# Five homes for the residual rows, gathers in another order, and half of the next features transposed ahead of the normalized outputs

## The chip, the cores and the metric

The kernel runs on the 8 cores of one Trainium2 chip, all in one launch. Each core takes half of one of four sequences (2048 tokens of 1024 features). The metric is the device time in microseconds of the slowest core; less is better. The cores don't talk to each other.

## The reference, cut to what matters

```python
x = L0_attn_hidden_states                       # 4 x 4096 x 1024, f32
x = layernorm(x + attn(x))                      # linear attention, 16 heads
x = layernorm(x + ffn(x))                       # 1 of 8 experts for each sequence

def attn(x):
    q, k, v = x @ Wq.T, x @ Wk.T, x @ Wv.T      # q, k: 16 features a head, v: 64
    qf, kf = outer(norm(q)), outer(norm(k))     # 256 features a head
    # o_i = sum over j <= i of (qf_i . kf_j) v_j, divided by z_i = qf_i . cumsum(kf)_i
    return (o / (z + 1e-10)) @ Wo.T

def ffn(x):
    sel = argmax(softmax(gelu(x[:, -1] @ Wp1 + bp1) @ Wp2 + bp2))
    h = gelu(x @ W1[sel] + b1[sel])             # 1024 -> 2048
    return 0.3 * ((h @ W2[sel] + b2[sel]) @ Wo + bo)   # 2048 -> 1024 -> 1024
```

## The kernel before

Everything is written for raw engines: each engine has one instruction stream in a fixed order, and counters (semaphores) tie them together. A core works in chunks of 128 tokens, 16 of its own and 16 of the other half of its sequence. There are three stages.

1. Projection, 0 to about 208 us: 32 chunks are projected to k, q and v and added to the running state. For each own chunk `i` a copy of the state is kept in `pre[i]` (tensor `pre`, 16 x 1300 bf16 a partition).
2. Output stage, about 208 to 403 us: a loop of 16 iterations. Iteration `i` forms the attention outputs of chunk `i` in two halves (`output(i, 0)` and `output(i, 1)`, lines 498 to 509), computes the scores of chunk `i + 1`, transposes (`kq`, `qfT`, `oT`), and multiplies the normalized outputs of chunk `i - 1` by Wo (`wo`, line 527) in two halves.
3. Feed-forward, from about 403 us: four super-chunks of 512 tokens through W1 (line 646), W2 (line 671) and the last projection (line 683).

What happens around the change, in the output stage:

- TensorE transposes through two PSUM buffers in turn (`tb`). `T_ORDER` is the order in which the transposes use them; a transpose waits until ScalarE has copied out the one two places ahead. ScalarE copies them in the same order (lines 768, 774, 790).
- VectorE in iteration `i` first does `residual(i - 2)` (line 1087): it adds the product of `wo(i - 2)` to the residual rows of that chunk, in place. Then come the two divisions that normalize the outputs (lines 1073 to 1077), the features of chunk `i + 2` (line 994), and the statistics `var1(i - 2)` (lines 1093 to 1098). `output(i, 1)` uses the PSUM buffer that `residual(i - 2)` reads, so TensorE waits there until `residual(i - 2)` is done.
- ScalarE ends iteration `i` with `norm1(i - 3)` (line 802), which reads the residual rows of chunk `i - 3` and counts the semaphore `x1`.
- SyncE's DMA queue loads the residual rows (`xres`, 512 KB a chunk, line 336) into three homes `xr[i % 3]` of the tensor `xr`. The load of chunk `i` waits for `norm1(i - 3)`. Ahead of the load of chunk 8 stand the four DMA transposes of the first super-chunk (line 317) and ahead of that of chunk 6 the row of the output bias (line 329, 512 KB).
- GpSimd masks the scores and issues its own DMAs: the two gathers of W1 (line 249, end of iterations 4 and 6, 4 MB each at the source), the four gathers of W2 (line 256, parts 0, 1, 2, 3 at the end of iterations 9, 10, 11, 13, 2 MB each at the source) and the two halves of the last weight `wo2` (lines 287 and 288, iteration 14, 2 MB each). The W2 parts overwrite `pre`, and part `f` waits until the outputs of the chunks whose copies it overwrites are done.

Of the kernel before, what the change touches and what calls it, by code (L numbers as in the profile page):

```python
# [6 lines left out]
F32 = mybir.dt.float32  # L7
# [13 lines left out]
NO = 16  # L21
# [12 lines left out]
C_E8, C_ONE, C_N = 350, 358, 486  # L34


T_ORDER = [("kq", 0), ("qfT", 0), ("qfT", 1), ("rt", 0)]
T_ORDER += [("kq", 1), ("oT", 0), ("qfT", 2), ("qfT", 3), ("kq", 2), ("rt", 1)]
for _i in range(1, NO):
    T_ORDER += [("kq", _i + 2)] if _i + 2 < NO else []  # L40
    T_ORDER += [("rt", 2 * _i)] if _i <= 3 else []
    T_ORDER += [("oT", _i)]
    T_ORDER += [("qfT", 2 * _i + 2), ("qfT", 2 * _i + 3)] if _i + 1 < NO else []
    T_ORDER += [("rt", 2 * _i + 1)] if _i <= 2 else []
T_AT = {u: n for n, u in enumerate(T_ORDER)}
NT = len(T_ORDER)
# [29 lines left out]
def g_r(st, dt):  # L76
# [3 lines left out]
SEMS = ("iota setup cst wo wo2_0 wo2_1 qf_last one wkc wqc qk_ps v_ps st_ps sq var std cr v kf pre pre8 stot "  # L80
        "sfree qf8 eo eoz xlb t_ps t s_ps s p_ps p qf mask var1 std1 rstd1 x1 wp rt1 rt2 rt3 rt4 rt5 idx bias "
        "w2 g_ps g bo xb var2 std2 rstd2 y st0 st1 m0 wk0 wk1 wq0 wq1 wq2 wq3 wv0 wv1 wv2 wv3 "
        "x0 x1b x2 x3 x4 x5 xr0 xr1 xr2 w1 xt ph yh").split()


def build_nc():
    nc = bass.Bass("TRN2", target_bir_lowering=False)
    d = {}
# [10 lines left out]
    with ExitStack() as stack:  # L99
# [65 lines left out]
        att = [ATT[:, 2048 * i:2048 * (i + 1)] for i in range(2)]  # L165
        BO = WP[:, 16384:18432].bitcast(F32)
        xr = [XR[:, 1024 * i:1024 * (i + 1)] for i in range(3)]
        kT = [KQ[:, 896 * i:896 * i + 256] for i in range(2)]
        qeo = [KQ[:, 896 * i + 256:896 * i + 768] for i in range(2)]
        qf8T = [KQ[:, 896 * i + 768:896 * i + 896] for i in range(2)]  # L170
# [24 lines left out]
        def _(eng):  # L195
# [73 lines left out]
            for i in range(NO):  # L269
                if i + 1 < NO:  # L270
                    masks(i + 1, 0)
                    masks(i + 1, 2)
                if i + 3 < NO:
                    even_odd(i + 3)
                if i == 4:
                    eng.wait_ge(s["idx"], 1)
                    eng.indirect_dma_start(CF[:, C_B1:C_B1 + 16], None, d["b1"],
                                           bass.IndirectOffsetOnAxis(ap=idx[:, 24:25], axis=0)).then_inc(s["bias"], 16)
                    eng.indirect_dma_start(CF[:, C_B2:C_B2 + 8], None, d["b2"],
                                           bass.IndirectOffsetOnAxis(ap=idx[:, 24:25], axis=0)).then_inc(s["bias"], 16)  # L280
                if i in (4, 6):
                    load_w1((i - 4) // 2)
                if i in (9, 10, 11, 13):
                    load_w2((9, 10, 11, 13).index(i))
                if i == 14:
                    eng.wait_ge(s["t_ps"], T_AT["kq", 10] + 1)
                    eng.dma_start(WO2[:, 0:4096], d["wo2"][:, 0:4096]).then_inc(s["wo2_0"], 16)
                    eng.dma_start(WO2[:, 4096:8192], d["wo2"][:, 4096:8192]).then_inc(s["wo2_1"], 16)
            eng.wait_ge(s["bo"], 1)

            eng.wait_ge(s["t_ps"], T_AT["qfT", 2 * NO - 1] + 1)
# [8 lines left out]
        @blk.sync  # L300
        def _(eng):
            for j in range(2):
                eng.dma_start(wstage[0][:, 1024 * j:1024 * (j + 1)],
                              d["wk"][:, 1024 * j:1024 * (j + 1)]).then_inc(s["wk%d" % j], 16)

            eng.dma_start(CF[:, C_GB:C_GB + 58], d["cst"]).then_inc(s["cst"], 16)

            eng.wait_ge(s["v_ps"], 2)
            for j in range(4):
                eng.dma_start(wstage[1][:, 512 * j:512 * (j + 1)],  # L310
                              d["wq"][:, 512 * j:512 * (j + 1)]).then_inc(s["wq%d" % j], 16)
            eng.wait_ge(s["v_ps"], 4 * NO)
            eng.dma_start(WP1, d["wp1"]).then_inc(s["wp"], 16)
            def transposes(sc):

                for tc in range(4):
                    eng.dma_start_transpose(x1t3[:, :, 128 * tc:128 * (tc + 1)],  # L317
                                            vx[4 * sc + tc][:, 0:1024]).then_inc(s["xt"], 16)


            eng.wait_ge(s["t_ps"], T_AT["qfT", 1] + 1)
            for i in range(NO):
                if i == 2:

                    eng.wait_ge(s["t_ps"], T_AT["rt", 0] + 1)
                if i == 6:

                    eng.wait_ge(s["t_ps"], T_AT["rt", 5] + 1)
                    eng.dma_start(BO, d["bo"].broadcast_to([128, D])).then_inc(s["m0"], 16)
                if i >= 3:  # L330
                    eng.wait_ge(s["x1"], i - 2)
                if i == 8:

                    eng.wait_ge(s["t_ps"], T_AT["rt", 1] + 1)
                    transposes(0)
                eng.dma_start(xr[i % 3], d["xres"][128 * i:128 * (i + 1), :]).then_inc(s["xr%d" % (i % 3)], 16)

            def store(i):
                eng.wait_ge(s["y"], i + 1)
                if i < NO - 1:  # L340
                    eng.dma_start(out_h[128 * i:128 * (i + 1), :],
                                  YO[:, 1024 * (i % 2):1024 * (i % 2 + 1)]).then_inc(s["st%d" % (i % 2)], 16)
                    return
                eng.dma_start(out_h[128 * i:128 * (i + 1), 0:512], YO[:, 1024:1536]).then_inc(s["st1"], 16)
                eng.wait_ge(s["yh"], 1)
                eng.dma_start(out_h[128 * i:128 * (i + 1), 512:1024], YO[:, 1536:2048]).then_inc(s["st1"], 16)

            for sc in range(4):
                if sc < 3:

                    eng.wait_ge(s["x1"], 4 * sc + 8)
                    eng.wait_ge(s["g_ps"], g_h(sc, 15) + 1)
                    transposes(sc + 1)
                for i in range(4 * sc - 1 if sc > 0 else 0, 4 * sc + 3 if sc < 3 else NO):
                    store(i)
            eng.wait_ge(s["st0"], 8 * 16)
            eng.wait_ge(s["st1"], 9 * 16)

        @blk.tensor
        def _(eng):  # L360
# [244 lines left out]
            for i in range(NO):  # L605
                output(i, 0)
                if 0 < i < NO - 2:
                    kq(i + 2)
                output(i, 1)
                if i == 0:  # L610
                    kq(1)
                if i + 1 < NO:
                    scores(i + 1, 0)
                    scores(i + 1, 1)
                if i in (1, 2, 3):
                    router(2 * i)
                if i > 0:
                    wo(i - 1, 0)
                oT(i)
                if i + 1 < NO:  # L620
                    qfT(i + 1, 0)
                    scores(i + 1, 2)
                    scores(i + 1, 3)
                if i == 0:
                    router_out(0)
                    router_out(1)
                if i + 1 < NO:
                    qfT(i + 1, 1)
                if i == 0:
                    kq(2)  # L630
                if i in (0, 1, 2):
                    router(2 * i + 1)
                if i > 0:
                    wo(i - 1, 1)
# [55 lines left out]
        def _(eng):  # L690
# [107 lines left out]
            def norm1(i):  # L798

                o = 8 * (i % 2)  # L800
                eng.wait_ge(s["rstd1"], i + 1)
                eng.activation(vx[i][:, 0:1024], xr[i % 3], AF.Identity, bias=st[:, o + 4:o + 5],
                               scale=st[:, o + 3:o + 4]).then_inc(s["x1"], 1)

            def router(n):
# [27 lines left out]
            for i in range(NO):  # L833
                if i == 0:
                    kq(1)
                elif i + 2 < NO:
                    kq(i + 2)
                if i + 1 < NO:
                    scores(i + 1, 0)
                    scores(i + 1, 1)  # L840
                if i in (1, 2, 3):
                    router(2 * i)
                oT(i)
                if i + 1 < NO:
                    qfT(i + 1, 0)
                    scores(i + 1, 2)
                    scores(i + 1, 3)
                    qfT(i + 1, 1)
                if i == 0:
                    kq(2)  # L850
                if i in (0, 1, 2):
                    router(2 * i + 1)
                if i >= 3:
                    norm1(i - 3)
                if i >= 2:
                    std1(i - 2)
# [39 lines left out]
        def _(eng):  # L896
# [184 lines left out]
            def residual(i):  # L1081

                n = p_wo(i)
                y = xr[i % 3]
                eng.wait_ge(s["p_ps"], n + 1)
                eng.wait_ge(s["xr%d" % (i % 3)], 16 * (i // 3 + 1))
                eng.tensor_tensor(y, y, pp[n % 2][:], ALU.add).then_inc(s["p"], 1)  # L1087

            def var1(i):

                o = 8 * (i % 2)
                y = xr[i % 3]
                eng.bn_stats(st[:, 16:22], y[:, 0:512])
                eng.bn_stats(st[:, 22:28], y[:, 512:1024])
                eng.drain()
# [207 lines left out]
```

## Time and profile before

| what | value |
|---|---|
| median of the runs | 692.75 us (692.44 and 693.05) |
| the profiled execution | 693.05 us |
| span of its slowest core, core 6 | 691.5 us |
| spans of the eight cores | 672.5 to 691.5 us |
| TensorE busy on core 6 | 621.0 us (90%) |
| VectorE, ScalarE, GpSimd busy | 334.7, 305.4, 139.4 us |
| DMA, mean over the span | 69 GB/s |

The profiled execution is one of the two runs. Its time is 1.55 us above the span of its slowest core: what lies before the first and after the last instruction. Unless another core is named, a row is of core 6.

### The profile page before, as it was taken

The page shows a single profiled execution, that of the slowest core. Times are in us where ns is not written, and L with a number is a line of the kernel's source. Part 1 is how long each engine was busy: PE and PEld are TensorE (multiplying, and loading weights), DVE is VectorE, ACT ScalarE, POOL GpSimd, SP SyncE. Part 2 cuts the span into 40 slices and gives each one's busy share as a digit, 9 for nine tenths or more (in the row PEclk, how much of TensorE's full clock was granted, in tenths as well). Part 3 has the DMA queues.
Part 4 walks back from the last instruction along what each step waited for, and adds up shares of the span by engine and source line. Part 5 has one row for each costly group of instructions (what it writes and reads, how often), then busy time and mean ns, then how long its engine had stood idle before and what let it go on. Part 6 is the DMA issues. An engine that isn't in the chain of part 4 may idle for free.

```text
span 691.5 us, 12517 instructions; the slowest of 8 cores (672.5 to 691.5 us)
## 1 busy us (share of the span) xinstructions
PE 621.0 (90%) x4283; PEld 318.7 (46%) x4283; DVE 334.7 (48%) x774; ACT 305.4 (44%) x474; POOL 139.4 (20%) x185
## 2 busy tenths in 40 slices
PE   1899999999997987966787699999999999999995
PEld 0455555445555654533354444444444444444442
DVE  5377876989996457845676440006000600060006
ACT  0333336445566366744474546215322532253224
POOL 4001101212114234522443304002200220022000
PEclk9999999999996699988898999999999999999998
DMA  8952592312103000891954650302030203020003
GB/s 147 167 100 47 77 152 44 50 22 42 17 12 113 2 2 31 160 196 47 180 108 107 136 139 1 62 0 93 1 61 1 122 1 62 1 122 1 1 0 153
DMA packets 29550, 48.05 MB, mean 69 GB/s; under 512 B 18464, under 2 KB 18480, under 8 KB 28336
## 3 DMA queue, kind: packets, MB, share of 16 engines
q0 software_dynamic: 6544, 23.08, 19.9%
q1 hardware_dynamic: 22944, 24.15, 12.4%
q8 instruction: 37, 0.61, 0.4%
q14 instruction: 25, 0.20, 0.1%
HBM read 57.71 MB, written 8.39 MB: 96 GB/s over the span
## 4 chain that ended last, share of the span: by engine, by line
PE 73%; DMA 9%; DVE 6%; ACT 4%; issue 3%; DVEq 3%; SPq 1%; POOL 1%; ACTq 0%; POOLq 0%
PE p L671 16%; PE p L646 16%; PE p L403 13%; PE p L683 7%; DMA xr<-xres 7%; PE p L371 6%; PE p L527 5%; DMA wproj<-xo 2%; PE p L418 2%; DVE xr L1087 2%; ACT qfT L774 1%; PE p L479 1%; SPq L317 1%; PE p L421 1%; DVEq L961 1%
## 5 line engine op out<-in xcount | busy, mean ns | idle before, releaser
L1203 DVE SCALAR_TENSOR_TENSOR xr<-p,feat 128x1024 f32<-128x1024 f32 x8 | 9.8, 1224 | 216.8 <-PE p L683 216.8
L646 PE MATMUL p<-x1T,wproj 128*128 128x512 bf16 x512 | 111.5, 379 | 0.6 <-ACT wo_h L870 0.6
L671 PE MATMUL p<-wo_h,pre 128*128 128x512 bf16 x512 | 111.2, 379 | 0.0
L403 PE MATMUL p<-wproj 128*128 128x512 bf16 x480 | 109.0, 380 | 0.0
L646 PEld LDWEIGHTS p<-x1T,wproj 128*128 128x128 bf16 x512 | 50.0, 98 | 61.2 <-issue 1.1
L671 PEld LDWEIGHTS p<-wo_h,pre 128*128 128x128 bf16 x512 | 50.1, 98 | 60.4
L244 POOL TENSOR_SCALAR_AFFINE_SELECT att<-att 128x512 bf16<-128x512 bf16 x64 | 54.6, 876 | 112.3 <-ACT att L784 112.1
L403 PEld LDWEIGHTS p<-wproj 128*128 128x128 bf16 x480 | 47.0, 98 | 54.4 <-issue 1.3
L712 ACT CAST vx<-p 128x512 bf16<-128x512 f32 x64 | 37.2, 587 | 62.4 <-PE p L403 62.4
L870 ACT ACTIVATE wo_h<-p,cf 128x512 bf16<-128x512 f32 x64 | 42.8, 686 | 47.7 <-PE p L646 47.6
L879 ACT ACTIVATE xn<-p,cf 128x512 bf16<-128x512 f32 x32 | 22.0, 687 | 88.5 <-PE p L671 88.5
L994 DVE TENSOR_TENSOR feat<-xn 128x2048 bf16<-128x2048 bf16 x47 | 60.4, 1284 | 0.5 <-issue 0.5
L298 POOL TENSOR_TENSOR feat<-vx,wproj 128x1024 f32<-128x1024 bf16 x8 | 16.9, 2134 | 199.5 <-DVE st L1221 174.0
L683 PE MATMUL p<-xn 128*128 128x512 bf16 x256 | 55.9, 379 | 0.0
L371 PE MATMUL p<-wproj 128*128 128x256 bf16 (+1 forms) x256 | 49.0, 336 | 2.6 <-DVE att L962 2.6
L1087 DVE TENSOR_TENSOR xr<-xr,p 128x1024 f32<-128x1024 f32 x16 | 19.5, 1221 | 49.9 <-DMA xr<-xres 25.2
L683 PEld LDWEIGHTS p<-xn 128*128 128x128 bf16 x256 | 25.0, 98 | 30.2
L498 PE MATMUL p<-pre,qfT 128*128 128x65 bf16 x256 | 14.9, 206 | 26.1 <-DVE xr L1087 25.6
L784 ACT ACTIVATE att<-p 128x512 bf16<-128x512 f32 x64 | 35.3, 613 | 2.5 <-PE p L479 2.5
L527 PE MATMUL p<-wo_h,oT 128*128 128x512 bf16 x128 | 36.3, 435 | 0.0
L527 PE MATMUL p<-wo_h,xn 128*128 128x512 bf16 x128 | 35.8, 432 | 0.0
L768 ACT COPY kq<-p 128x896 bf16<-128x896 bf16 x16 | 14.5, 906 | 45.3 <-PE p L509 41.8
(187 smaller groups left out, 797.6 us busy)
## 6 DMA issues: line engine op xcount, KB each, us to landing
xr<-xres SPq DMA_DIRECT2D x16, 512.0 KB, 5.4
out<-qfT SPq DMA_DIRECT2D x15, 512.0 KB, 2.6
wproj<-xo POOLq DMA_DIRECT2D x16, 256.0 KB, 6.8
wproj<-xw POOLq DMA_DIRECT2D x16, 256.0 KB, 4.0
wproj<-wv POOLq DMA_DIRECT2D x4, 512.0 KB, 15.8
wo_h<-wo POOLq DMA_DIRECT2D x1, 2048.0 KB, 19.0
xn<-wo POOLq DMA_DIRECT2D x2, 1024.0 KB, 11.4
pre<-wk SPq DMA_DIRECT2D x2, 512.0 KB, 5.3
```

The costliest lines, as they stand in the source:

```text
L244: eng.affine_select(a4, a4, pattern=[[0, 4], [1, 128]], compare_op=ALU.is_ge, fill=0.0, base=0, channel_multiplier=-1).then_inc(s["mask"], 1)
L371: ins = eng.matmul(qkb[n % 2][:, c0:512], x[:, 128 * k:128 * (k + 1)], wqk3[:, k, c0:512], start=(k == 0), stop=(k == 7))
L403: ins = eng.matmul(vb[n % 3], x[:, 128 * k:128 * (k + 1)], wv3[:, k, 512 * w:512 * (w + 1)], start=(k == 0), stop=(k == 7))
L527: ins = eng.matmul(pp[n % 2][:, 512 * w:512 * (w + 1)], OT[i % 2][:, 128 * k:128 * (k + 1)], WO[:, 1024 * k + 512 * w:1024 * k + 512 * (w ...
L646: ins = eng.matmul(g, W1E[:, 2048 * k + 128 * ft:2048 * k + 128 * (ft + 1)], x1t3[:, k, :], start=(k == 0), stop=(k == 7))
L671: ins = eng.matmul(g, W2E[:, 1024 * f + 128 * dt:1024 * f + 128 * (dt + 1)], HSB[:, 512 * f:512 * (f + 1)], start=(f == 0), stop=(f == 15))
L683: ins = eng.matmul(pp[n % 2][:, 512 * w:512 * (w + 1)], RT[:, 512 * k + 128 * tc:512 * k + 128 * (tc + 1)], WO2[:, 1024 * k + 512 * w:1024 ...
L712: eng.copy(v3[:, 8 * w:8 * (w + 1), 0:64], vb[n % 3].rearrange("p (h c) -> p h c", c=64)).then_inc(s["v"], 1)
L784: eng.activation(att[i % 2][:, 512 * u:512 * (u + 1)], sb[n % 2], AF.Square, scale=0.25).then_inc(s["s"], 1)
L870: eng.activation(HSB[:, 512 * ft:512 * (ft + 1)], g, AF.Gelu, bias=CF[:, C_B1 + ft:C_B1 + ft + 1]).then_inc(s["g"], 1)
L994: return eng.tensor_tensor(dst.rearrange("p (h d i) -> p h d i", d=8, i=16), window(x, 0, [[24, 16], [0, 8], [1, 16]]), window(x, 0, [[24, ...
L1087: eng.tensor_tensor(y, y, pp[n % 2][:], ALU.add).then_inc(s["p"], 1)
```

## The change

- Homes: the residual rows get five homes instead of three. Two of them lie in `pre`, in the first 4096 columns, which hold the state copies of chunks 0 to 3. `RES` gives each chunk its home: chunks 0 to 9 go round all five, chunks 10 to 15 use the first three only. A load waits for `norm1` of the chunk that had the home before (for chunks 5 to 12 that is chunk `i - 5`, for 13 to 15 chunk `i - 3`). The first loads into the two new homes (chunks 3 and 4) wait for the outputs of chunks 1 and 3.
- Gathers: parts 1, 2, 3 of W2 are issued at the end of iterations 8, 10, 12; part 0, which lies on the new homes, at the end of iteration 13 and after `norm1(9)`. The halves of `wo2` are issued at the end of iterations 11 and 14, each with its own wait for a transpose of `kq`.
- The four DMA transposes of the first super-chunk stand behind the load of chunk 12 instead of ahead of that of chunk 8, and their wait for `rt 1` is gone.
- Transposes: from iteration 1 on, `qfT(i + 1, 0)` stands ahead of `oT(i)`, on TensorE and on ScalarE. Iteration 0 keeps its order.

```diff
+RES = [0, 1, 2, 3, 4, 0, 1, 2, 3, 4, 0, 1, 2, 0, 1, 2]
+RES_USE = [RES[:_i].count(RES[_i]) for _i in range(NO)]
+RES_PREV = [max([_j for _j in range(_i) if RES[_j] == RES[_i]], default=-1) for _i in range(NO)]
...
     T_ORDER += [("rt", 2 * _i)] if _i <= 3 else []
+    T_ORDER += [("qfT", 2 * _i + 2)] if _i + 1 < NO else []
     T_ORDER += [("oT", _i)]
-    T_ORDER += [("qfT", 2 * _i + 2), ("qfT", 2 * _i + 3)] if _i + 1 < NO else []
+    T_ORDER += [("qfT", 2 * _i + 3)] if _i + 1 < NO else []
...
+        res = xr + [PRE[:, 2048 * i:2048 * (i + 1)].bitcast(F32) for i in range(2)]
...
-                if i in (9, 10, 11, 13):
-                    load_w2((9, 10, 11, 13).index(i))
-                if i == 14:
-                    eng.wait_ge(s["t_ps"], T_AT["kq", 10] + 1)
-                    eng.dma_start(WO2[:, 0:4096], d["wo2"][:, 0:4096]).then_inc(s["wo2_0"], 16)
-                    eng.dma_start(WO2[:, 4096:8192], d["wo2"][:, 4096:8192]).then_inc(s["wo2_1"], 16)
+                if i in (8, 10, 12):
+                    load_w2(i // 2 - 3)
+                if i == 13:
+                    eng.wait_ge(s["x1"], max(_j for _j in range(NO) if RES[_j] >= 3) + 1)
+                    load_w2(0)
+                if i in (11, 14):
+                    eng.wait_ge(s["t_ps"], T_AT["kq", 7 if i == 11 else NO - 1] + 1)
+                    k = (i - 11) // 3
+                    eng.dma_start(WO2[:, 4096 * k:4096 * (k + 1)],
+                                  d["wo2"][:, 4096 * k:4096 * (k + 1)]).then_inc(s["wo2_%d" % k], 16)
...
-                if i >= 3:
-                    eng.wait_ge(s["x1"], i - 2)
-                if i == 8:
-                    eng.wait_ge(s["t_ps"], T_AT["rt", 1] + 1)
+                if i in (3, 4):
+                    eng.wait_ge(s["p_ps"], p_o(1 if i == 3 else 3, 1) + 1)
+                elif RES_PREV[i] >= 0:
+                    eng.wait_ge(s["x1"], RES_PREV[i] + 1)
+                eng.dma_start(res[RES[i]], d["xres"][128 * i:128 * (i + 1), :]).then_inc(s["xr%d" % RES[i]], 16)
+                if i == 12:
                     transposes(0)
-                eng.dma_start(xr[i % 3], d["xres"][128 * i:128 * (i + 1), :]).then_inc(s["xr%d" % (i % 3)], 16)
...
                 if i > 0:
                     wo(i - 1, 0)
+                if i > 0 and i + 1 < NO:
+                    qfT(i + 1, 0)
                 oT(i)
+                if i == 0:
+                    qfT(1, 0)
                 if i + 1 < NO:
-                    qfT(i + 1, 0)
                     scores(i + 1, 2)
                     scores(i + 1, 3)
```

`residual`, `var1` and `norm1` read `res[RES[i]]` instead of `xr[i % 3]`, and ScalarE's order changes as TensorE's does.

## Rows read from the trace of the kernel before

**Rows 1.** Spans and granted TensorE clocks of three of the eight cores.

```profile
core 0: 683.0 us, clock 0.954
...
core 6: 691.5 us, clock 0.949
core 7: 672.5 us, clock 0.966
```

**Rows 2.** The page: the chain that ended last, shares by line.

```profile
PE p L671 16%; PE p L646 16%; PE p L403 13%; PE p L683 7%; DMA xr<-xres 7%; PE p L371 6%; PE p L527 5%; DMA wproj<-xo 2%; PE p L418 2%; DVE xr L1087 2%; ACT qfT L774 1%; PE p L479 1%; SPq L317 1%; PE p L421 1%; DVEq L961 1%
```

**Rows 3.** The residual's line: what it waited for, who waited for it (us, times).

```profile
  DMA xr<-xres: 25.2, 6
...
  PE p L498: 25.6, 14
```

**Rows 4.** Timeline of PE: start us, duration us, line, operation, idle before.

```profile
283.93 0.42 PE L498 MATMUL p<-pre,qfT 128*128 128x65 bf16 x8
...
287.00 1.90 PE L527 MATMUL p<-wo_h,xn 128*128 128x512 bf16 x8
...
290.75 0.61 PE L469 MATMUL p<-ident,feat 128*128 128x128 bf16 x8 [0.64 <-ACT oT L790]
...
292.92 0.42 PE L498 MATMUL p<-pre,qfT 128*128 128x65 bf16 x8
...
299.00 0.60 PE L498 MATMUL p<-pre,qfT 128*128 128x65 bf16 x8 [4.57 <-DVE xr L1087]
...
300.96 3.50 PE L527 MATMUL p<-wo_h,oT 128*128 128x512 bf16 x8
...
372.70 0.60 PE L498 MATMUL p<-pre,qfT 128*128 128x65 bf16 x8 [3.56 <-DVE xr L1087]
...
391.68 0.42 PE L498 MATMUL p<-pre,qfT 128*128 128x65 bf16 x8
...
396.48 0.60 PE L498 MATMUL p<-pre,qfT 128*128 128x65 bf16 x8 [3.80 <-DVE xr L1087]
...
402.67 3.62 PE L646 MATMUL p<-x1T,wproj 128*128 128x512 bf16 x16
```

**Rows 5.** Timeline of DVE, two residuals in a row.

```profile
275.27 1.22 DVE L1087 TENSOR_TENSOR xr<-xr,p 128x1024 f32<-128x1024 f32 x1 [1.99 <-PE p L527]
...
284.27 1.22 DVE L1087 TENSOR_TENSOR xr<-xr,p 128x1024 f32<-128x1024 f32 x1
```

**Rows 6.** Timeline of PE on core 0.

```profile
283.51 0.61 PE L517 MATMUL p<-ident,osb 128*128 128x128 bf16 x8 [2.34 <-DVE osb L1077]
...
287.70 0.42 PE L498 MATMUL p<-pre,qfT 128*128 128x65 bf16 x8
...
384.43 0.42 PE L498 MATMUL p<-pre,qfT 128*128 128x65 bf16 x8
...
394.11 3.19 PE L646 MATMUL p<-x1T,wproj 128*128 128x512 bf16 x14
```

**Rows 7.** DMA of the residual rows: landing times of all 16 loads.

```profile
DMA to landing us min/median/max: 3.4/5.4/19.4
```

**Rows 8.** The chain in order of time: start us, us, what.

```profile
294.51 19.39 DMA xr<-xres
...
384.27 10.64 DMA xr<-xres
```

**Rows 9.** Timeline of the SyncE queue: the four transposes.

```profile
326.90 7.14 SPq L317 DMA_TRANSPOSE x1T<-vx  x4
```

**Rows 10.** Windows: busy us of PE, PEld, DVE, ACT, POOL; clock, DMA share, GB/s.

```profile
276.00:315.00 39.00, 26.92 (x280) 15.96 (x278) 23.13 (x52) 21.71 (x32) 15.89 (x22) 0.91 0.87 177
327.00:345.00 18.00, 13.04 (x121) 7.26 (x122) 11.83 (x26) 8.92 (x13) 6.88 (x9) 0.82 0.95 177
351.00:375.00 24.00, 18.42 (x205) 11.27 (x206) 17.52 (x41) 14.95 (x22) 9.45 (x14) 0.95 0.70 154
384.00:411.00 27.00, 22.07 (x165) 11.64 (x166) 13.11 (x31) 11.35 (x16) 3.69 (x7) 0.94 0.77 176
```

More of the change, by code:

```diff
@@ L82 @@
         "w2 g_ps g bo xb var2 std2 rstd2 y st0 st1 m0 wk0 wk1 wq0 wq1 wq2 wq3 wv0 wv1 wv2 wv3 "
-        "x0 x1b x2 x3 x4 x5 xr0 xr1 xr2 w1 xt ph yh").split()
+        "x0 x1b x2 x3 x4 x5 xr0 xr1 xr2 xr3 xr4 w1 xt ph yh").split()
 def build_nc():
@@ L801, in norm1 @@
                 eng.wait_ge(s["rstd1"], i + 1)
-                eng.activation(vx[i][:, 0:1024], xr[i % 3], AF.Identity, bias=st[:, o + 4:o + 5],
+                eng.activation(vx[i][:, 0:1024], res[RES[i]], AF.Identity, bias=st[:, o + 4:o + 5],
                                scale=st[:, o + 3:o + 4]).then_inc(s["x1"], 1)
@@ L842, in _ @@
                     router(2 * i)
+                if i > 0 and i + 1 < NO:
+                    qfT(i + 1, 0)
                 oT(i)
+                if i == 0:
+                    qfT(1, 0)
                 if i + 1 < NO:
-                    qfT(i + 1, 0)
                     scores(i + 1, 2)
@@ L1083, in residual @@
                 n = p_wo(i)
-                y = xr[i % 3]
+                y = res[RES[i]]
                 eng.wait_ge(s["p_ps"], n + 1)
-                eng.wait_ge(s["xr%d" % (i % 3)], 16 * (i // 3 + 1))
+                eng.wait_ge(s["xr%d" % RES[i]], 16 * (RES_USE[i] + 1))
                 eng.tensor_tensor(y, y, pp[n % 2][:], ALU.add).then_inc(s["p"], 1)
@@ L1091, in var1 @@
                 o = 8 * (i % 2)
-                y = xr[i % 3]
+                y = res[RES[i]]
                 eng.bn_stats(st[:, 16:22], y[:, 0:512])
```

## The prediction, as it was put on record

> **What bounds the kernel now.** I read the spans of the cores first. They lie 19 us apart, from 672.5 us on core 7 to 691.5 us on core 6 [rows 1], although all cores run the same program on equal amounts of data. Only the slowest counts, so what matters is the worst core's bad luck, not the mean. The chain that ended last says where that luck lies: matmuls hold most of it, and among them stand 7% for the loads of the residual rows, some 45 us of waiting for DMA [rows 2]. The residual's own line gives the cost to the engines: VectorE sat idle for 25.2 us in six waits for those loads, and TensorE for 25.6 us behind the residual [rows 3].
>
> Next I followed TensorE through the output stage. An iteration that nothing disturbs takes 9.0 us: output starts at 283.93 and again at 292.92. The next output half then waits 4.57 us for the residual, and there are five such waits above 3.5 us, the last two of 3.56 and 3.80 us [rows 4]. A wait costs more than its length: before it the eight matmuls of a Wo half took 1.90 us, behind it 3.50 us [rows 4], with the granted clock at the lower of its two levels (1.2 instead of 2.4 GHz) for a few us; in the windows with such stalls the mean clock is 0.82 to 0.95 [rows 10].
>
> What makes 9.0 us the floor: VectorE's residuals start at 275.27 and 284.27, and before the second VectorE was not idle [rows 5]. So VectorE has some 9 us of work in an iteration and sets the pace, and TensorE waits a little (0.64 us for ScalarE's copy in one place [rows 4]). When the stalls go, the stage runs at 9.0 us an iteration and not faster.
>
> **Five homes.** Before, the load of chunk i starts when norm1(i-3) is done, at the end of iteration i, and residual(i) needs it at the start of iteration i+2: one iteration of 9.0 us of lead. Quiet loads land in 3.4 us, the median takes 5.4, the worst 19.4 [rows 7]. The worst was issued at 294.51, beside a gather of W1; one issued at 384.27 beside a W2 part took 10.64 us [rows 8]. Both are above 9, so TensorE stalled. With five homes the loads of chunks 5 to 12 start two iterations earlier and have 27 us of lead, more than 19.4. Chunks 3 and 4 come earlier still. I cost these waits at nothing. Chunk 13 again has one iteration of lead, and stands beside a W2 part (part 0 now, part 3 before) at the same place. So this stall stays. Loads 14 and 15 are not waited for by an output half.
>
> The sum, by core, from the start of output 6 on, since the first iterations are left as they are. Core 6: 283.93 + 9 iterations x 9.0 = 364.9 for the start of output 15. Its last stretch, 391.68 to 402.67, is 10.99 us with the stall of chunk 13 in it [rows 4]. That gives 375.9 for the first W1 matmul instead of 402.67: 26.8 us less. Core 0: 287.70 + 81.0 = 368.7, plus its last stretch of 384.43 to 394.11 = 9.68, gives 378.4 instead of 394.11: 15.7 us less [rows 6]. The rest of the kernel is the feed-forward, with no change. New spans: 691.5 - 26.8 = 664.7 for core 6, and 683.0 - 15.7 = 667.3 for core 0 [rows 1]. Core 0 is now the slowest of the two, because of a late start into iteration 6 that the change does not touch (2.34 us of waiting for VectorE at 283.51 [rows 6], which the load in question did not cause). With the 1.55 us around the span this is 668.9 us. The profiled execution is 0.3 us above the median of the two runs, which I neglect.
>
> **The gathers.** I checked that the DMA engines can do the same work in less time. Share times length over the four busy windows: 0.87 x 39 + 0.95 x 18 + 0.70 x 24 + 0.77 x 27 = 88.6 us of all 16 engines [rows 10]. From 279 us, when the first gather of W1 goes out, to 378 us there are 99 us, and the last wo2 half isn't needed before the last projection, far behind. So throughput does not bind, but it comes near. From the end of iteration 10 one big transfer is issued in every iteration: part 2, first half of wo2, part 3, part 0, second half of wo2. Before there were gaps between them (no gather in iteration 12). My estimate of one such transfer alone is 6 us of all engines: the 16.8 us of the window at 351 to 375, less three residual loads at about 1.5 us, are two parts of W2. With that, iterations 10 to 13 bring four transfers (24 us), the transposes (7 us, the time that SyncE's queue took over them [rows 9]) and two loads (3 us): 34 us in 36. The load of chunk 13 meets a backlog of 0 to 3 us that it did not meet before. I take 1 us. Bounds: nothing, and a landing as late as the worst seen (19.4 instead of 10.6 us: 8.8 us more). I take a value near the lower end since the row of 384.27 is the same load beside the same kind of gather. W2 is needed 32 us behind the first W1 matmul at the earliest (16 blocks of eight matmuls for W1 and 2 for Wo, each block half of the 3.62 us that two take [rows 4]), and wo2 later: no wait there.
>
> **The queues.** On SyncE's queue the transposes no longer hold up chunk 8 (7.14 us [rows 9]) and the load of chunk 13 behind them waits for norm1(10) three iterations later anyway. They are due at the first W1 matmul, some 40 us after their issue. The new wait of GpSimd for norm1(9) at the end of iteration 13 was met an iteration earlier, so the masks behind it don't wait. The new waits of the loads of chunks 3 and 4 for outputs 1 and 3 queue only loads that have over 20 us. All at nothing, each covered by at least one iteration of 9 us.
>
> **The transposes.** Half a `qfT` is 0.6 us of TensorE [rows 4], moved ahead of `oT`. Before, ScalarE copied `oT` first and TensorE waited 0.64 us for that copy before the second `qfT` half. Now it waits for the copy of the first `qfT` half, which is as long and starts at the same point. So the bubble stays. The move pays only where `oT` has to wait for VectorE, 2.34 us at 283.51 on core 0 [rows 6], and there by the 0.6 us of the transposes at most. The outputs are copied 1 us later and used an iteration later. Bounds: -0.6 us for each such place, 0 otherwise; I take 0.
>
> Sum: 668.9 + 1 = 670 us, 3.3% below 692.75.
>
> **Rule and row.** The load issued at 294.51 took 19.39 us beside a 4 MB gather, the one at 384.27 took 10.64 us beside a 2 MB part [rows 8]: landing follows the size of the gather issued just ahead. The Trainium skill, DMA: Bandwidth & Descriptors, section Queues, rings and completion order, has each DMA engine go round its queues packet by packet, by which a load would share with the gather in progress and not wait out a backlog; that gives the 670 us. The same section has the semaphore increment land only after every earlier write of that engine across its queues, which speaks against this change, since it packs the gathers closer; where it decides, the time is that of the first rival. The trace shows landings of both kinds (5.4 in the median, 19.4 at worst [rows 7]).
>
> **The rivals.**
> - The stall only moves (18%). The load of chunk 13 waits for the gathers queued ahead of it, part 3, part 0 and the rest of the transposes, and lands 19.4 us after its issue instead of about 10.6. The price is 8.8 us and the slow clock behind it, 1.6 us for one Wo half (3.50 - 1.90 [rows 4]). Time: 669 + 10.4 = 679 us, with 675 to 686 for its case. For it: the 34 us of work in 36. Against: a short load has got through beside a W1 gather, as the median of 5.4 shows.
> - No stall at all and the core 0 delay gone (8%). If chunk 13 comes in time and the late start on core 0 does not come back, core 6's own sum without its 3.80 us wait and 1.6 us of clock holds: 664.7 + 1.55 - 5.4 = 661 us.
> - The homes don't free what they should (5%): the waits put down to the loads turn into waits for Wo products at the lower clock, and only half of core 6's 26.8 us comes back: 679 to 688 us. VectorE's idle time names the load, which speaks against it.
> - Slower (3%). The first W1 matmul waits for the four transposes of the first super-chunk. Now they are issued around 333 us beside part 2 and the first half of wo2, in one queue. If each landed only after 19.4 us (the worst load), and one behind the other, the last would land at 333 + 78 = 411 us, 33 us behind 378: 670 + 33 = 703 us. It decides from the point where a transpose needs more than (378 - 333) / 4 = 11 us; in quiet the four took 7.14 us together.
>
> **How the numbers follow.** The forecast case (one stall left, 664 to 675) has 66%, the rivals 18, 8, 5 and 3. The range that leaves out no more than 2 in 10 reaches from 662 to 681. Faster by over 2% means below 678.9, about what a measurement of this kernel can tell from no change. That is the forecast, the 661 case and half of the first rival: 83%. Within 2%: the rest of the first and third rival, 14%. Slower: 3%.
>
> **What would show it.** The residual's line should wait for DMA at most once or twice, by under 6 us. Starts of output 6 to 15 should lie 9.0 us apart on all cores, the last one late by the stall of chunk 13. The cores' spans should lie closer together than 19 us. The 0.64 us bubble should stand before the second `qfT` half, now released by the copy of the first. The first W1 matmul should come at 376 to 380 us on each slow core. I am wrong if VectorE or ScalarE shows new idle time in iterations 10 to 14, or if the transposes or W2 arrive late.

## The result and the profile after

The changed kernel takes 708.8 us in the median of 13 runs (695.95 to 720.54), the kernel before 689.6 us in 12 (686.53 to 693.16). By the medians it is 2.8% slower, where 670 us had been forecast. The ratio is 1.0164, with a 95% interval of 1.0109 to 1.0219: slower, though by this measure not surely by 2%. All ratios leave out runs in which one die looks disturbed: here only the 3 shortest of the 13 runs stay, since a core that meets the trouble described below looks like that too, and e1_plain, e7_serial, e8_best, e12_three_homes and e14_part2_late lose one run each, of 706 to 763 us, with all four cores of one die long.

The cores of the profiled execution (709.3 us), as in [rows 1]:

```profile
core 0: 665.7 us, clock 0.966
core 1: 707.8 us, clock 0.937
core 2: 669.2 us, clock 0.963
core 3: 664.2 us, clock 0.971
core 4: 664.0 us, clock 0.968
core 5: 659.6 us, clock 0.974
core 6: 660.0 us, clock 0.973
core 7: 704.7 us, clock 0.946
```

Six cores lie at 659.6 to 669.2 us, where the forecast had put all eight. Two lie 35 to 39 us above the highest of these. Over the 13 runs, 44 of 104 core spans are over 680 us, at least two in each run and not always the same cores. The time is that of the slowest of eight, so each of the 13 runs has it.

The page's chain, which answers to [rows 2], has a newcomer: line 330, the DMA transposes on SyncE's queue.

```profile
PE p L688 16%; PE p L663 15%; PE p L417 13%; PE p L700 7%; SPq L330 7%; PE p L385 6%; PE p L541 4%; DMA xr<-xres 3%; DMA wproj<-xo 2%; PE p L432 2%; DVE xr L1107 1%; DVEq L1115 1%; PE p L435 1%; DVEq L981 1%; PE p L483 1%
```

What the residual's line waited for, on core 1 (us, times), to compare with [rows 3]:

```profile
  DMA xr<-xres: 41.8, 1
```

And on core 0:

```profile
  DMA xr<-xres: 4.4, 1
```

The five to seven waits for the loads that the cores had before have become one, on every core. On core 0 it is short; on core 1 this single wait is longer than the six of core 6 before together. TensorE on core 0, as in [rows 4] and [rows 6]:

```profile
285.06 0.64 PE L512 MATMUL p<-pre,qfT 128*128 128x65 bf16 x8
...
303.09 0.42 PE L512 MATMUL p<-pre,qfT 128*128 128x65 bf16 x8
...
312.08 0.42 PE L512 MATMUL p<-pre,qfT 128*128 128x65 bf16 x8
...
318.90 0.61 PE L483 MATMUL p<-ident,feat 128*128 128x128 bf16 x8 [0.64 <-ACT qfT L791]
...
367.21 0.42 PE L512 MATMUL p<-pre,qfT 128*128 128x65 bf16 x8
...
370.37 0.42 PE L512 MATMUL p<-pre,qfT 128*128 128x65 bf16 x8 [2.16 <-DVE xr L1107]
...
376.85 3.62 PE L663 MATMUL p<-x1T,wproj 128*128 128x512 bf16 x16
```

From the start of output 6 (285.06) to that of output 15 (367.21) are 82.15 us for nine iterations: 9.1 us each, with no wait above 0.82 us among them. VectorE keeps the pace of [rows 5]:

```profile
294.43 1.22 DVE L1107 TENSOR_TENSOR xr<-xr,p 128x1024 f32<-128x1024 f32 x1
303.43 1.22 DVE L1107 TENSOR_TENSOR xr<-xr,p 128x1024 f32<-128x1024 f32 x1
```

On core 1 it goes as well up to the transposes, and then:

```profile
372.87 0.42 PE L512 MATMUL p<-pre,qfT 128*128 128x65 bf16 x8
411.29 0.60 PE L512 MATMUL p<-pre,qfT 128*128 128x65 bf16 x8 [37.42 <-DVE xr L1107]
418.88 3.62 PE L663 MATMUL p<-x1T,wproj 128*128 128x512 bf16 x16
```

SyncE's queue on core 1, to compare with [rows 9]:

```profile
334.07 51.33 SPq L330 DMA_TRANSPOSE x1T<-vx  x4
385.49 34.24 SPq L348 DMA_DIRECT2D xr<-xres  x3
```

And on core 0:

```profile
332.04 17.75 SPq L330 DMA_TRANSPOSE x1T<-vx  x4
359.80 18.18 SPq L348 DMA_DIRECT2D xr<-xres  x3
```

The four transposes, 7.14 us of the queue before, hold it for 17.75 us on core 0 and for 51.33 us on core 1. The load of chunk 13 stands behind them and is issued at 385.49 instead of about 360. Its wait is not the only thing wrong, though. The first half of wo2 is issued while the transposes of core 1 are under way:

```profile
333.10 0.96 POOL L263 DMA_INDIRECT pre<-W,idx  x1 [0.16 <-issue]
342.50 0.59 POOL L300 DMA_DIRECT2D xn<-wo  x1
```

Windows of core 1 and then of core 0 (columns as in [rows 10]):

```profile
344.00:404.00 60.00, 25.74 (x251) 15.14 (x249) 17.95 (x39) 20.27 (x29) 12.52 (x17) 0.71 1.25 87
```

```profile
344.00:384.00 40.00, 34.31 (x309) 19.16 (x307) 24.32 (x53) 22.47 (x33) 12.54 (x17) 0.96 0.76 160
```

Over these 60 us core 1 moves 87 GB/s at a mean DMA share of 1.25 (above 1, the times of packets overlap); core 0 moves 160 GB/s at 0.76. The stretch isn't even: windows of 4 us on core 1 have between 18 GB/s (348 to 352 us) and 167 GB/s (368 to 372 us). Landing times of the four W2 parts, core 1 and then core 0:

```profile
DMA to landing us min/median/max: 11.6/19.3/37.6
```

```profile
DMA to landing us min/median/max: 8.8/9.9/10.4
```

The single packets, the pieces in which the DMA engines move data, show how it begins. On core 1, 15 packets of 8 KB of GpSimd's transfers start between 346.3 and 352.4 us and take 6.2 to 15.7 us each. On the six cores not caught no packet between 205 and 430 us takes over 4 us, and none does on any core of the kernel before.

I call a core caught when it shows this stretch, and, in a run without a trace, when its span is over 680 us and not all cores of its die are long.

### The profile page after: what moved, and what is told of

It reads as the page before. It is cut to its first block, busy times and chain, and to the rows that moved or that the text cites. A ratio compares the mean times of both kernels' runs of the same rounds, so it can differ in the third digit from the quotient of the medians.

```text
span 707.8 us, 12518 instructions; the slowest of 8 cores (659.6 to 707.8 us)
## 1 busy us (share of the span) xinstructions
PE 617.5 (87%) x4283; PEld 317.3 (45%) x4283; DVE 336.4 (48%) x774; ACT 305.4 (43%) x474; POOL 139.3 (20%) x185
## 4 chain that ended last, share of the span: by engine, by line
PE 69%; SPq 7%; DVE 7%; DMA 6%; DVEq 4%; ACT 3%; issue 3%; POOL 1%; another core or an unknown queue 0%; ACTq 0%; POOLq 0%
PE p L688 16%; PE p L663 15%; PE p L417 13%; PE p L700 7%; SPq L330 7%; PE p L385 6%; PE p L541 4%; DMA xr<-xres 3%; DMA wproj<-xo 2%; PE p L432 2%; DVE xr L1107 1%; DVEq L1115 1%; PE p L435 1%; DVEq L981 1%; PE p L483 1%
## 5 line engine op out<-in xcount | busy, mean ns | idle before, releaser
L791 ACT COPY qfT<-p 128x1024 bf16<-128x1024 bf16 x32 | 33.0, 1032 | 21.9 <-PE p L483 21.9
L1107 DVE TENSOR_TENSOR xr<-xr,p 128x1024 f32<-128x1024 f32 x12 | 14.7, 1221 | 58.4 <-DMA xr<-xres 41.8
```

## The experiments

All are edits of the changed kernel unless said otherwise. Times are medians of device time; the kernel before, run beside them, lay at 689.5 to 692.8 us in the several sets.

**e1_plain: other bytes in the place of the transposes.**

```diff
+                    if sc == 0:
+                        eng.dma_start(X1T[:, 1024 * tc:1024 * (tc + 1)], vx[tc][:, 0:1024]).then_inc(s["xt"], 16)
+                        continue
                     eng.dma_start_transpose(...)
```

> The changed kernel, with the four DMA transposes of the first super-chunk replaced by four plain copies of the same 256 KB each, at the same place of SyncE's queue, counting the same semaphore (so the first super-chunk is multiplied untransposed: the computation is changed there). Theory A: DMA transposes that run beside GpSimd's gathers are what gets slow (51 us for four on core 1), and the load of chunk 13 stands behind them. Then the copies take a few us, no core waits over 6 us for the residual of chunk 13, all cores span 655 to 672 us and the time is 665 to 672 us. Rival B: the gathers are packed so densely that any transfer of SyncE's is late there. Then the copies are late as well, and the time stays at 700 to 715 us.

Measured: 671.6 us, ratio 0.9736 (0.9685 to 0.9787), spans 659.2 to 668.6 us. The copies hold the queue of core 1 for 2.46 us:

```profile
327.97 2.46 SPq L331 DMA_DIRECT2D x1T<-vx  x4
```

The same number of bytes, from the same tiles, in the same queue, at the same time as the same gathers: no core is caught. So it takes the transposes. Density (B) falls. The residual of chunk 13 waits for its load by 4.7 to 7.2 us, on core 7 more than the 6 us expected.

**e2_gap: part 2 of W2 one iteration earlier.**

```diff
-                if i in (8, 10, 12):
-                    load_w2(i // 2 - 3)
+                if i in (8, 9, 12):
+                    load_w2({8: 1, 9: 2, 12: 3}[i])
```

> The changed kernel, with part 2 of W2 issued one iteration earlier (end of iteration 9 instead of 10), so that no gather is issued together with the transposes. Theory A: the transposes meet only the last 2 to 4 us of a gather and are done in some 8 to 12 us on every core: time 667 to 675 us. Rival B (density over the whole stretch): the same bytes in the same 45 us, so the time stays near 705 us. Between: fewer cores are caught, 680 to 700 us.

Measured: 670.8 us, ratio 0.9740 (0.9688 to 0.9792), spans 657.2 to 672.5 us. The transposes on core 1:

```profile
334.10 8.29 SPq L330 DMA_TRANSPOSE x1T<-vx  x4
```

They take 6.5 to 8.8 us on the eight cores. Moving one gather by one iteration turns a loss of 2.8% into a gain of 3.0%, both by the medians.

**e3_load13_act: is it the place in the queue?**

ScalarE issues the load, behind norm1(10), and SyncE leaves it out.

```diff
+                if i == 13:
+                    eng.wait_ge(s["x1"], 11)
+                    eng.dma_start(res[RES[13]], d["xres"][128 * 13:128 * 14, :]).then_inc(s["xr0"], 16)
```

> The changed kernel, with the load of chunk 13 issued by ScalarE behind its norm1(10), so that it doesn't stand behind the transposes in SyncE's queue. Theory A with the queue as the way of the damage: the transposes are as slow as before on the caught cores (around 50 us), but the stall for chunk 13 is gone or under 8 us; what is left is the wait of the first W1 matmul for the transposes, issued at 333 and done near 388 instead of 376: time 680 to 692 us. Rival C (the slow stretch slows every transfer, whichever queue it is in): the load of chunk 13 lands just as late, and the time stays at 700 to 715 us.

Measured: 710.45 us, ratio 1.026 (1.0184 to 1.0337); four of eight cores caught in the profiled run. On core 7 ScalarE issues the load at 360.00:

```profile
360.00 0.38 ACTq L880 DMA_DIRECT2D xr<-xres  x1
```

```profile
407.43 0.60 PE L513 MATMUL p<-pre,qfT 128*128 128x65 bf16 x8 [39.02 <-DVE xr L1111]
```

It was issued on time, in another queue, and landed 45.9 us later; the second half of wo2 took 42.1 us. My theory of the queue fell here: the load was late although it stood in another queue than the transposes, so its place behind them isn't what makes it late, and taking it away gave no time back.

**e4_tr8: the transposes where they were, ahead of the load of chunk 8.** There they start with the second gather of W1.

```diff
-                if i == 12:
+                if i == 8:
+                    eng.wait_ge(s["t_ps"], T_AT["rt", 1] + 1)
                     transposes(0)
```

(The call now stands ahead of the load of the same iteration.)

> The changed kernel, with the transposes back ahead of the load of chunk 8, as in the kernel before (with their wait for rt 1); with five homes that is the end of iteration 6, where the second gather of W1 (4 MB, about 19 us) is issued. Theory A: they run beside a gather again and get slow on some cores, the loads of chunks 8 and later are stuck for up to 50 us, of which the 27 us of lead cover a part: stalls of 10 to 30 us on the caught cores, time 685 to 705 us. Rival: only W2 and wo2 (the dense stretch) do harm, then 665 to 675 us.

Measured: 678.3 us, ratio 0.9845 (0.9779 to 0.9912), no core caught in the traced run. One span of the other three runs, 681.3 us, is just over 680. No packet takes over 4 us either. The time lies between the two predictions. The transposes take 16.5 to 20.7 us beside the 4 MB gather, and on three of the eight cores the residual of a chunk loaded behind them waits 3.3 to 6.2 us. This speaks against "a transpose beside a gather is enough". Part 1 of W2 follows when they are nearly through; on core 4 it comes 3.4 us before the queue is free of them:

```profile
294.83 20.73 SPq L330 DMA_TRANSPOSE x1T<-vx  x4
312.13 0.97 POOL L263 DMA_INDIRECT pre<-W,idx  x1
```

There the last transpose landed near 325 us, and core 4 was not caught. So a second GpSimd transfer during the last of the transposes is not always enough.

**e5_wo2_late and e6_swap: which of the two neighbours.** In the changed kernel part 2 of W2 goes out 1 us before the transposes and the first half of wo2 some 9 us later. e5 moves that half to iteration 14; e6 exchanges the two.

e5, which issues both halves at iteration 14:

```diff
-                if i in (11, 14):
...
+                if i == 14:
```

e6, with parts 1, 2, 3 at iterations 8, 11, 12 and the halves of wo2 at 10 and 14:

```diff
-                if i in (8, 10, 12):
-                    load_w2(i // 2 - 3)
+                if i in (8, 11, 12):
+                    load_w2({8: 1, 11: 2, 12: 3}[i])
...
-                if i in (11, 14):
...
+                if i in (10, 14):
```

> The changed kernel, with the first half of wo2 back at the end of iteration 14 instead of 11; the transposes still go out with part 2 of W2. Theory A1 (transposes beside one 2 MB gather are enough to start the slow stretch): still caught on some cores, 695 to 712 us. Theory A2 (the slow stretch needs a second GpSimd transfer issued while the transposes are unfinished): the transposes take 15 to 18 us, no core waits over 8 us for chunk 13, and the time is 668 to 676 us.

Measured: 670.9 us, ratio 0.9688 (0.9639 to 0.9736); none caught, spans 661.9 to 669.7 us. The transposes take 11.3 to 14.0 us, less than the 15 to 18 expected; on core 1:

```profile
330.82 13.36 SPq L329 DMA_TRANSPOSE x1T<-vx  x4
```

> The changed kernel, with part 2 of W2 and the first half of wo2 exchanged: the direct copy from f32 to bf16 goes out with the transposes, the gather follows an iteration later. Theory A3 (it is the indirect gather that disturbs the transposes): the transposes finish in about 10 us and the time is 668 to 680 us. Theory A2 (any two GpSimd transfers on top of each other with transposes between them): as the changed kernel, 695 to 712 us.

Measured: 673.6 us in the median of five runs (668.86 to 709.42), ratio 0.9673 (0.9608 to 0.9739) without the longest. In the run of 709.42 us one core of the eight had 707.9 us and the others 658 to 670: caught. In the profiled run the transposes took 11.7 to 20.6 us, and the packets of two cores bear the mark although their spans are 668.5 and 675.6 us: 14 of 8 KB take 4.1 to 6.3 us on core 5, and 16 take 6.8 to 16.2 us on core 7. So the trouble costs less in this order, and is not gone: one span of 40 over 680 us instead of 44 of 104. A3 is not shown, and neither is the plain form of A2, which had 695 to 712 us.

**e7_serial: one transpose at a time.**

```diff
+                    if sc == 0 and tc > 0:
+                        eng.wait_ge(s["xt"], 16 * tc)
```

> The changed kernel, with each of the four transposes issued only when the one before has landed. If several transposes in flight at once are what starts the slow stretch, it goes: each takes 4 to 8 us beside the gathers, 16 to 30 us in all, and the time is 668 to 678 us. If one transpose beside gathers is enough, the time stays at 695 to 715 us.

Measured: 683.7 us, ratio 0.9828 (0.9728 to 0.9928). Seven cores of the profiled run need 29 to 31 us for the four, one 52 us and then waits 24.0 us for the load of chunk 13:

```profile
329.02 52.14 SPq L332 DMA_TRANSPOSE x1T<-vx  x4
```

On that core 15 packets of 8 KB take 5.4 to 8.0 us, but slow spells alternate with quick ones. So the mark comes with a single transpose in flight too; a whole stretch of 60 us was not seen with one. One of the four runs took 720.52 us, with the four cores of one die at 700 to 719 us; it has no trace. Three more cores of the profiled run wait 12.0 to 12.4 us for the load of chunk 13, and the result is between the two predictions.

**e13_gate and e14_part2_late: the trigger once more.** e13 leaves everything in place and has GpSimd wait, at the end of iteration 11, for the transposes before it issues the half of wo2. e14 sends part 2 of W2 only then, together with that half.

e13:

```diff
+                    if k == 0:
+                        eng.wait_ge(s["xt"], 64)
```

e14:

```diff
-                if i in (8, 10, 12):
-                    load_w2(i // 2 - 3)
+                if i in (8, 11, 12):
+                    load_w2({8: 1, 11: 2, 12: 3}[i])
```

> The changed kernel; GpSimd issues the first half of wo2 at the same place (end of iteration 11), but only when the four transposes have landed. All else stays, part 2 of W2 with the transposes too. Theory A2 (a second GpSimd transfer on top of unfinished transposes starts the slow stretch): the transposes take 11 to 14 us as with wo2 late, no core is caught, 668 to 676 us. Rival: if transposes beside the one gather already do it now and then, or if the later parts do, some run is at 690 to 715 us.

Measured: 673.5 us (672.6 to 674.3), ratio 0.9772 (0.9752 to 0.9791), spans 659.5 to 672.5 us, none caught in four runs. GpSimd on core 1 waits 6.10 us, the transposes take 12.20 us:

```profile
328.23 12.20 SPq L332 DMA_TRANSPOSE x1T<-vx  x4
```

```profile
327.26 0.96 POOL L263 DMA_INDIRECT pre<-W,idx  x1 [0.16 <-issue]
342.81 0.60 POOL L302 DMA_DIRECT2D xn<-wo  x1 [6.10 <-DMA x1T<-vx]
```

> The changed kernel with part 2 of W2 one iteration later (end of iteration 11, just ahead of the first half of wo2), so the transposes start with no GpSimd transfer in flight, and two follow some 9 us later, when the transposes, 7 to 8 us long, are just over. Theory A2: no catch, 668 to 676 us, though the bytes of iterations 11 to 14 are packed more densely than in the changed kernel. Rival B (density): 690 us or more.

Measured: 673.2 us, ratio 0.9752 (0.9729 to 0.9774), spans of three of the four runs up to 672.6 us. The fourth took 706.06 us, above the range expected: the four cores of one die had 700 to 704 us at granted clocks of 0.88 to 0.92, where single caught cores of the changed kernel have 0.93 to 0.96. It has no trace, so whether its transposes were slow is open. In the profiled run the transposes, alone, take 6.0 to 7.4 us, though 2 MB more than in the changed kernel follow within the next iteration, and no packet takes over 4 us.

**e9_hoist_only and e10_gap_nohoist: the move of the transposes on TensorE by itself.** e9 is the kernel before with only that; e10 the kernel with the gap without it.

```diff
+    T_ORDER += [("qfT", 2 * _i + 2)] if _i + 1 < NO else []
     T_ORDER += [("oT", _i)]
-    T_ORDER += [("qfT", 2 * _i + 2), ("qfT", 2 * _i + 3)] if _i + 1 < NO else []
+    T_ORDER += [("qfT", 2 * _i + 3)] if _i + 1 < NO else []
```

> The kernel before with nothing but the hoist: half of the next features is transposed ahead of the normalized outputs, on TensorE and ScalarE, from iteration 1 on. Theory: the bubble of 0.64 us stays, released by another copy, and no other wait ends earlier: 0 us, at most -3 us. Rival: outputs copied 1 us later delay something in iterations 1 to 4: +1 to +5 us.

> The kernel with the gap, without the hoist. By the same theory within 1.5 us of the kernel with the gap (670.8 us). Rival: the hoist is worth 2 us or more where nothing else stalls.

Measured: e9 691.7 us, ratio 1.0012 (0.9983 to 1.0041). e10 671.3 us (0.9706, 0.9669 to 0.9743) beside 670.9 us for the kernel with the gap in the same set (below). The bubble is there in e9, released by the other copy:

```profile
290.57 0.61 PE L470 MATMUL p<-ident,feat 128*128 128x128 bf16 x8 [0.64 <-ACT qfT L778]
```

Nothing in either setting.

**e11_gap_again and e12_three_homes: is it the homes or the gathers?** e11 repeats e2. e12 is the same kernel with `RES = [_i % 3 for _i in range(NO)]`, the waits that go with it, and the transposes behind the load of chunk 10.

> The kernel with the gap once more, beside the other runs of this call. With the transposes clear of two overlapping GpSimd transfers it should never be caught: every run 668 to 675 us. If a run in ten is caught on some core, it shows as 690 to 715 us.

> The kernel with the gap, but with the three homes of before (transposes behind the load of chunk 10, part 0 of W2 still at the end of iteration 13). Theory: the homes carry the gain; the loads have 9 us of lead again, those beside the second gather of W1 and beside each part stall: 685 to 695 us, as before or a little better. Rival: the order of the gathers carries a good part of the gain: 672 to 682 us.

Measured: e11 670.9 us (668.21 to 672.10 in six runs), ratio 0.9698 (0.9660 to 0.9736). e12 691.2 us, ratio 0.9978 (0.9949 to 1.0008). The residual's waits in e12 are those of [rows 3] again:

```profile
  DMA xr<-xres: 25.3, 6
```

The homes carry all of the 20 us. The order of the gathers gives nothing with three homes.

**e8_best: the last stall too.** The gap, and chunk 13 in home 3, chunk 14 in home 0, chunk 15 in home 1; part 0 of W2 behind the loop, after norm1(13); the second half of wo2 at the end of iteration 13.

```diff
-RES = [0, 1, 2, 3, 4, 0, 1, 2, 3, 4, 0, 1, 2, 0, 1, 2]
+RES = [0, 1, 2, 3, 4, 0, 1, 2, 3, 4, 0, 1, 2, 3, 0, 1]
...
+            eng.wait_ge(s["x1"], max(_j for _j in range(NO) if RES[_j] >= 3) + 1)
+            load_w2(0)
             eng.wait_ge(s["bo"], 1)
```

> The kernel with the gap (part 2 of W2 one iteration earlier), and in addition chunk 13 in home 3, chunk 14 in home 0, chunk 15 in home 1, so that no load has less than 27 us of lead; part 0 of W2 goes out after norm1(13), behind the loop, and the second half of wo2 at the end of iteration 13. If the 4 to 7.5 us of waiting for chunk 13 are the only stall left, it goes without a successor: 662 to 667 us. Rival: the wait moves to the first W2 matmul, since part 0 is issued some 28 us ahead of it: 671 us or more.

Measured: 667.2 us, ratio 0.9635 (0.9588 to 0.9681), spans 656.2 to 665.7 us. No residual waits for a load on the slowest core, and the last output half waits 0.82 us instead of 3.80:

```profile
371.85 0.41 PE L509 MATMUL p<-pre,qfT 128*128 128x65 bf16 x8 [0.82 <-DVE pre L1104]
```

W2 was not waited for. This version beats both kernels: 3.6% less than before.

## Why the prediction was wrong

The step that failed is the one on the queues: the four transposes, moved behind the load of chunk 12, were costed "all at nothing". The cost came from 7.14 us, the time that they took where core 6 had moved nothing by DMA from 318 to 327 us and issued the next gather only at 335.20. The window they were moved into held part 2 of W2 and, 9 us later, half of wo2. There they take 15.7 to 27.4 us on the cores that are not caught, and on the others a stretch of some 60 us at about half the DMA rate comes with them: TensorE waits 37.42 us on core 1. The DMA sum of 34 us of work in 36 counted them at 7 us, and so saw a backlog of 0 to 3 us.

The rival that ended slower had the transposes, their neighbours (part 2 and half of wo2) and nearly the time: 703 us, 708.8 measured. It had the last transpose land at 411 us; on core 7 it landed near 404, and the first W1 matmul came at 415.80 there and at 418.88 on core 1. That the size fits is luck: the sum put four landings of 19.4 us one behind the other, and on core 7 they took 18.4, 45.7, 53.8 and 41.6 us, side by side. The rival failed in two more points. It got 3%, because I priced a landing from the worst load and found that unlikely, and did not ask what eight draws do to the slowest core. With 44 of 104 spans caught, a run without one would be the exception. And it had the first W1 matmul wait for the transposes, whereas the residual of chunk 13, which stands ahead of it, waited first, for a load that was slowed with all the rest.

The first rival (the load lands late behind the gathers that were queued ahead, 679 us) named the right victim with the wrong cause: in e1_plain the same gathers stand ahead of it and it is waited for by 4.7 to 7.2 us, where that rival would give some 12.6 (3.80 + 8.8).

What held:
- The cost of the loads with three homes, and that five homes take it away. Of six waits on core 6 one was left, and e12_three_homes, which puts them back, gives back all of the gain.
- The pace of 9.0 us set by VectorE: 9.1 us on core 0.
- The stall of chunk 13: the last stretch of core 0 was forecast at 9.68 us and took 376.85 - 367.21 = 9.64 us. The load beside part 0 landed in 9.0 us there. Its first W1 matmul was forecast at 378.4 and came at 376.85, and here two errors partly cancel: output 6 started at 285.06 instead of 287.70, so the late start did not come back, and the nine iterations took 82.15 us instead of 81.0.
- The sum for a kernel without the transposes' trouble, 670 us: e2_gap and e5_wo2_late gave 670.8 and 670.9, e11_gap_again 670.9.
- The hoist at 0: 1.0012 in one setting, 0.4 us in the other, both within their noise.
- W2 and wo2 were not waited for.

On the rules: on core 0 the load of chunk 13, issued at 359.80, took 9.0 us. Part 3 had landed by then, and part 0, issued at 358.70, took 9.5 us. The two landed within 0.6 us of each other, so this load doesn't tell whether the queues took turns or it waited the gather out. The Trainium skill, DMA: Bandwidth & Descriptors, section Rules for kernel authors, says that "A transpose next to ordinary DMAs needs nothing". That line is about corrupted outputs. As far as time goes the runs disagree: next to two of GpSimd's transfers the transposes cost a core up to 40.05 us of waiting (core 7 of the changed kernel), and a wait of GpSimd for the transposes, 6.10 us on core 1 of e13_gate, takes this away.

What is open: what in the DMA engines holds the packets up, why it catches some cores and not others in the same run, and why the exchange of two transfers (e6_swap) makes it rare. What is shown is that it needs the DMA transposes (e1_plain), that one gather beside them didn't start it in eight runs (e5_wo2_late, e13_gate), and that, the run of 706.06 us of e14_part2_late left open, it showed only where a second GpSimd transfer was issued well before they were through (the changed kernel, e3_load13_act, e6_swap, e7_serial). It doesn't show on every core where that is so, and it did not show in the ten runs of e2_gap and e11_gap_again nor in the traced run of e4_tr8, where the second came near their end.

## What to carry to other kernels

More homes for a buffer that is loaded just in time are worth what the profile says its waits cost, and with nothing else in the way the sum over the iterations came out within 1 us here (670 us against 670.8 to 670.9), with some luck on core 0. Before a transfer is moved to a place where it is "not due for long", look at what else is in flight there, and take its duration from a row where it had such neighbours; if there is no such row, that is the largest unknown of the forecast. Where the slowest of eight cores counts, a mishap that catches a core in two of five is a certainty, and a small gap or one wait that keeps DMA transposes clear of stacked gathers is cheap.

## What the runs showed that I had not expected

- Four DMA transposes of 128 x 1024 bf16 took 6.0 to 7.4 us of SyncE's queue alone (e14_part2_late), 11.3 to 14.0 us beside one 2 MB gather (e5_wo2_late), 16.5 to 20.7 us beside a 4 MB gather (e4_tr8), and 36 to 54 us on caught cores (e3_load13_act).
- On every core that was caught in a traced run (changed kernel and e3_load13_act), 15 or more DMA packets of 8 KB took over 4 us, the longest 11 to 16 us, while the transposes ran. The same mark, at less cost, was on two cores of e6_swap and one of e7_serial. No packet between 205 and 430 us took over 4 us on any other core of any traced run.
- In a caught stretch (87 GB/s at a share of 1.25) a load from another engine's queue is late as well (45.9 us for 512 KB). The rate comes back when the transposes are through: on core 7 the last landed near 404 us, and on core 1 these windows follow each other while the second half of wo2 is still under way:

```profile
396.00:400.00 4.00, 0.00 (x0) 0.00 (x0) 0.00 (x0) 0.00 (x0) 0.00 (x0) 0.50 1.56 35
400.00:404.00 4.00, 0.00 (x0) 0.00 (x0) 0.00 (x0) 0.00 (x0) 0.00 (x0) 0.50 1.13 91
404.00:408.00 4.00, 0.00 (x0) 0.00 (x0) 0.00 (x0) 0.00 (x0) 0.00 (x0) 0.50 0.65 207
```
